# An audio tower on one core: the sort levels of the second edge list placed inside the batches of the first

### What is the reference?

```python
h = tok(x, W)                          # xw * softmax(xw @ W) over 4 frames, summed
h = h + attn(layernorm(h))             # ((x Wa^T)(x Wb^T)^T without its diagonal) (x Wu^T + b) / N, times Wr^T, + x
h = h + ffn(layernorm(h))
# ffn: hh = (x @ W_gat) as 4 heads x 4 experts; every token also has an edge to itself
e = leaky_relu(a_src[src] + a_dst[dst], 0.2)
ee = exp(e - segment_max(e, dst)[dst])
alpha = ee / (segment_sum(ee, dst)[dst] + 1e-16)
agg = segment_sum(hh[src] * alpha[:, :, None], dst) + b_gat
scores = layernorm(agg, gamma, beta).reshape(M, 4, 4).mean(1)
w, topk_i = softmax over the two best of the 4 scores
out = sum over e of g_e * (gelu(x @ W1[e] + b1[e]) @ W2[e] + b2[e])   # g_e is w where e was chosen
```

### What was edited?

- The levels of the second list no longer run by themselves. Level after level is cut into five pieces (`rest_beside`), which stand in front of the waits of main batches 0 to 7. The cuts follow batch 9 and the decoding of the extra edges batch 10.
- The state starts from the self edge alone (`first_state`, beside the sort in rows). The far edges are counted after batch 11 and merged into the state there (`count_far`, `merge_far`).
- An expert slot is four tiles (65 slots). 22 run before the batches, two in each of batches 0 to 7 and four in each later one until all are done. On TensorE they stand between a batch's `given` products and its sums; on ScalarE after the weights' split.
- The normalised tokens lie as pairs of tiles on 128 partitions, so one transpose and one matmul with a two-block `w_ext` serve two tiles.
- Buffers: the row buffers 5 and 6 lie in the arena instead of the tiles `hidden`; the transposed hot matrices have one PSUM bank and one buffer instead of two each, and are made inside their batch instead of at the end of the one before. GpSimd's order of gathers is new.

```diff
@@ -56,9 +56,9 @@
     MC = TB * COLS
     XB = 16
     N_EXTRA = TILES // XB
-    ROWS_OF = (0, 1, 2, 3, 4, 5, 6, 0, 1, 2, 5, 6, 0, 1, 2, 5)
+    ROWS_OF = (0, 1, 2, 3, 4, 5, 6, 0, 1, 2, 0, 1, 2, 0, 1, 2)
+    ARENA_HOT = 7
     EXTRA_AFTER = 12
-    REST_AFTER = 6
...
-    GE = 8
+    GE = 4
     NG = TILES // GE
+    LEVEL_BATCHES = 8
+    CUTS_AFTER = 9
...
         rows = [carve(sort[0], 0, MC, ROW)[0], carve(sort[1], 0, MC, ROW)[0], sb("rows2", [P, MC, ROW])[:],
                 x_rows[:, 0:MC], x_rows[:, MC:2 * MC],
-                carve(hidden[0], 0, MC, ROW)[0], carve(hidden[1], 0, MC, ROW)[0]]
-
-        hot = [turned_x[:, i * MC * P // 2:(i + 1) * MC * P // 2].bitcast(BF16).rearrange("p (c n) -> p c n", n=P)
-               for i in range(2)]
-        hot_t = [turned_x[:, (2 + i) * MC * P // 2:(3 + i) * MC * P // 2].bitcast(BF16)
...
+                carve(arena, 48 * NE * F, MC, ROW)[0], carve(arena, 48 * NE * F + MC * ROW, MC, ROW)[0]]
+
+        hot = [turned_x[:, M // 2 + i * MC * P // 2:M // 2 + (i + 1) * MC * P // 2].bitcast(BF16)
+               .rearrange("p (c n) -> p c n", n=P) for i in range(2)]
+        hot_t_early = arena[:, 56 * NE * F:].bitcast(BF16).rearrange("p (c n) -> p c n", n=P)
+        hot_t_late = turned_x[:, 0:MC * P // 2].bitcast(BF16).rearrange("p (c n) -> p c n", n=P)
         fence = sb("fence", [P, STEP])
...
         EXPERTS = NE * NG + 1
-        EXPERT_ROWS = 12
-
-        def experts_at(k, part):
-            first = EXPERT_ROWS + 3 * (k - LOG_W - 1) + part
-            return range(first, first + 1 + part)
-
-        N_WEIGHTS = 20 + 3 * NE
+
+        SLOTS_AT = [0, 22]
+        for b in range(N_MAIN):
+            SLOTS_AT.append(min(EXPERTS, SLOTS_AT[-1] + (2 if b < LEVEL_BATCHES else 4)))
+
+        def experts_at(b):
+
+            return range(SLOTS_AT[b + 1], SLOTS_AT[b + 2])
+
+        def expert_tiles(n):
+
+            first = 2 * GE * (n // 2) + n % 2
+            return slice(first, first + 2 * GE - 1, 2)
...
                     g.indirect_dma_start(rows[buf][:, c, :], None, table,
@@ -658,11 +665,22 @@
             cut_words_of(1)
             pool.wait_ge(S["table_out"], 64)
             pool.wait_ge(S["src_ready"], 1)
-            for b in range(REST_AFTER):
+            for b in range(CUTS_AFTER + 1):
                 load_rows(b)
 
             pool.wait_ge(S["list_out"], 32)
             cut_words_of(2)
+
+            def extra_keys(n):
+                hold(pool, "extra_at_ready", n + 1)
...
+                                     bass.IndirectOffsetOnAxis(ap=extra_at[:, 0:1], axis=0))\
+                 .then_inc(S["x_keys_in"], 16)
+
+            load_rows(CUTS_AFTER + 1)
+            extra_keys(0)
+            for b in range(CUTS_AFTER + 2, EXTRA_AFTER):
+                load_rows(b)
             pool.wait_ge(S["passes_ready"], 1)
             passes = pool.value_load(sizes_i[0:1, 0:1], min_val=1, max_val=MAX_PASSES)
...
-                if b >= 2:
-                    act.wait_ge(ph.sem("given_done"), n - 1)
                 for j in range(groups):
                     act.wait_ge(ph.sem("hot_turned"), n * groups + j + 1)
-                    copy(hot_t[b % 2][:, j * 8:(j + 1) * 8].rearrange("p c n -> p (c n)"),
-                         pt[0][:, j % 2 * 512:(j % 2 + 1) * 512].bitcast(BF16)).then_inc(ph.sem("hot_t_ready"), 1)
-
-            def batch(ph, b, n, last):
+                    copy(hot_t_of(ph, b)[:, j * 8:(j + 1) * 8].rearrange("p c n -> p (c n)"),
+                         pt[0][:, 512:1024].bitcast(BF16)).then_inc(ph.sem("hot_t_ready"), 1)
+
...
+            def batch(ph, b, n, last):
+
+                levels = ph is MAIN and b < LEVEL_BATCHES
+                turned_l = MISC[0:ph.lanes, 128:128 + STEP // 2].bitcast(BF16)
                 act.wait_ge(ph.sem("logits_turned"), n + 1)
...
+                if levels and b >= 1:
+                    move_up(REST, LOG_W + b)
+                turn_hot(ph, b, n)
...
+                if levels and b >= 1:
+                    move_down(REST, LOG_W + b)
                 act.wait_ge(ph.sem("mid_go"), n + 1)
                 copy(wgt_b[:, 0:ph.cols, SUMS:2 * SUMS], wgt_rest[:, 0:ph.cols]).then_inc(ph.sem("wgt_mid"), 1)
+                if ph is MAIN:
+                    for j in experts_at(b):
+                        expert_slot(j)
                 if not last:
-                    turn_hot(ph, b + 1, n + 1)
+                    pack(ph, b + 1)
+                if levels and b + 1 < LEVEL_BATCHES:
+                    turned(REST, LOG_W + b + 1)
 
...
-                    for i in range(2):
-                        first = g * GE * P + i * 512
-                        ins = t.matmul(pt[2][:, i * 512:(i + 1) * 512], w1_s[:, e, :], xn2_t[:, first:first + 512],
-                                       start=True, stop=True)
-                    ins.then_inc(S["hidden_done"], 1)
+                    n, e = divmod(j, NE)
+                    half = slice(n % 2 * F, n % 2 * F + F)
+                    t.matmul(pt[3][:, 512:512 + GE * P], w1_s[half, e, :],
+                             xn2_t[half, n // 2 * GE * P:(n // 2 + 1) * GE * P], start=True, stop=True)\
+                     .then_inc(S["hidden_done"], 1)
                 if j >= 1:
...
             def turn_hot(ph, b, n):
 
                 hold(pe, ph.lead + "hot_ready", n + 1)
                 groups = ph.cols // 8
                 for j in range(groups):
-                    if b > 0 or j >= 2:
-                        hold(pe, ph.lead + "hot_t_ready", n * groups + j - 1)
+                    if b > 0 or j >= 1:
+                        hold(pe, ph.lead + "hot_t_ready", n * groups + j)
                     for c in range(8):
-                        ins = t.transpose(pt[0][:, j % 2 * 512 + c * P // 2:j % 2 * 512 + (c + 1) * P // 2]
-                                          .bitcast(BF16), hot[b % 2][:, j * 8 + c, :], ident_b[:])
+                        ins = t.transpose(pt[0][:, 512 + c * P // 2:512 + (c + 1) * P // 2].bitcast(BF16),
...
                     ins.then_inc(ph.sem("hot_turned"), 1)
 
-            def batch(ph, b, n, last):
...
                 hold(pe, ph.lead + "logits_packed", 2 * n + 2)
-                t.transpose(pt[1][0:ph.lanes, 0:P], packed[:, 0:ph.lanes], ident[:])
-                t.transpose(pt[1][0:ph.lanes, 128:128 + P // 2].bitcast(BF16), flags[:, 0:ph.lanes], ident_b[:])\
...
                 hold(pe, ph.lead + "top_done", n + 1)
-                t.transpose(pt[1][:, 256:256 + ph.lanes], top[0:ph.lanes, :], ident[0:ph.lanes, 0:ph.lanes])\
+                t.transpose(MISC[:, 256:256 + ph.lanes], top[0:ph.lanes, :], ident[0:ph.lanes, 0:ph.lanes])\
                  .then_inc(ph.sem("top_turned"), 1)
+                turn_hot(ph, b, n)
                 hold(pe, ph.lead + "tops_ready", n + 1)
                 for c in range(ph.cols):
...
-                    ins = t.matmul(pt[2][:, at:at + GCOLS], hot_t[b % 2][:, c, :],
+                    ins = t.matmul(pt[2][:, at:at + GCOLS], hot_t_of(ph, b)[:, c, :],
                                    dests[:, b * ph.tiles + c // ph.per_tile, :], start=True, stop=True)
                 ins.then_inc(ph.sem("given_done"), 1)
+                if levels:
+                    move_down(REST, LOG_W + b)
+                if ph is MAIN:
+                    for j in experts_at(b):
+                        expert_slot(j)
                 hold(pe, ph.lead + "wgt_ready", n + 1)
...
+
+            def first_state():
+
+                link(v.tensor_tensor(own, ext[:, :, HC:ROW], a_dst, ALU.add))
+                mark(v.scalar_tensor_tensor(mtop, own, 0.2, own, ALU.mult, ALU.max))
+                mark(v.tensor_copy(state[:, :, 0:HC], ext[:, :, 0:HC]))
+                mark(v.memset(state[:, :, HC:SUMS], 1.0))
+                mark(v.tensor_copy(lanes_row, iota[:]))
+
+            def split_dests():
+
+                link(v.tensor_copy(dests[:, :, 0:HEADS], a_dst))
+                link(v.tensor_tensor(dest_rest, a_dst, dests[:, :, 0:HEADS], ALU.subtract))
+                link(v.tensor_copy(dests[:, :, 2 * HEADS:3 * HEADS], dest_rest))
+                link(v.tensor_tensor(dests[:, :, 4 * HEADS:5 * HEADS], dest_rest, dests[:, :, 2 * HEADS:3 * HEADS],
+                                     ALU.subtract))
+
+            NEAR_STEPS = {1: cut_rows_near, 4: main_words, 8: main_keys, 9: main_sources, 12: first_state,
+                          14: split_dests, 20: clear_heads}
...
-            count_heads(REST)
-            dve.wait_ge(S["heads_counted"], 2)
+
+            def rest_beside(ph, b, place):
+
+                if ph is not MAIN or b >= LEVEL_BATCHES:
+                    return
+                k = LOG_W + b
+                if b == 0:
+                    if place == "top":
+                        whole_rows_start(REST)
+                        whole_rows(REST, 0, 2)
+                    elif place == "most":
+                        whole_rows(REST, 2, 4)
```

(128 more changed lines are left out.)

418 lines of the change are left out of this document (190 added, 228 removed).

### What does the profiler show before the change?

How to read it: one execution, slowest core, us unless ns; L and a number is a source line. 1 busy time by engine, 2 the same in 40 slices (tenths; PEclk the granted TensorE clock), 3 DMA queues, 4 the chain that set the end, 5 groups by cost and what they waited for, 6 DMA issues and landing times.

```text
span 1505.7 us, 13563 instructions
## 1 busy us (share of the span) xinstructions
PE 695.0 (46%) x4354; PEld 519.3 (34%) x4354; DVE 1091.1 (72%) x2518; ACT 390.4 (26%) x756; POOL 735.3 (49%) x709
## 2 busy tenths in 40 slices
PE   2424465489954896999884000332333311211221
PEld 1324355367743463565553000232322211211111
DVE  7999989897899833666576199666666534687776
ACT  0123333544322221222221000322323311233322
POOL 1665535500000577777003770377777777777400
PEclk9666666555555555555555555555555555555555
DMA  3010110000000101001000100010101010111100
GB/s 114 28 42 28 42 36 36 0 1 1 5 5 19 17 9 8 9 8 9 2 0 18 18 9 1 4 9 9 9 9 10 9 8 9 9 22 15 13 15 14
DMA packets 48057, 23.63 MB, mean 16 GB/s; under 512 B 28931, under 2 KB 46605, under 8 KB 47732
## 3 DMA queue, kind: packets, MB, share of 16 engines
q0 software_dynamic: 18912, 6.76, 5.0%
q1 hardware_dynamic: 20820, 15.37, 3.4%
q10 hardware_dynamic: 8256, 0.66, 0.4%
HBM read 17.61 MB, written 5.12 MB: 15 GB/s over the span
## 4 chain that ended last, share of the span: by engine, by line
DVE 38%; PE 25%; POOL 17%; issue 13%; ACT 5%; DMA 2%; POOLq 0%; DVEq 0%; SPq 0%; ACTq 0%
DVE sort L1280 10%; DVE sort L1279 9%; PE pt L1075 6%; PE pt L1064 6%; POOL hidden L647 6%; POOL sort L647 4%; POOL x_rows L693 4%; POOL rows L647 2%; DVE arena L1386 1%; ACT turned_x L705 1%; DVE arena L1385 1%; PE pt L1041 1%; PE pt L1050 1%; DVE turned_x L1748 1%; ACT xn L705 1%
## 5 line engine op out<-in xcount | busy, mean ns | idle before, releaser
L1279 DVE TENSOR_TENSOR sort<-sort 128x256 f32<-128x256 f32 (+1 forms) x522 | 274.2, 525 | 56.9 <-ACT sort L705 52.4
L1280 DVE TENSOR_TENSOR sort<-sort 128x256 f32<-128x256 f32 (+1 forms) x522 | 271.7, 520 | 0.0
L647 POOL DMA_INDIRECT sort<-table,src_main x192 | 187.0, 974 | 119.2 <-issue 57.9
L647 POOL DMA_INDIRECT hidden<-table,src_main x160 | 154.9, 968 | 143.4 <-ACT arena L705 95.0
L1064 PE MATMUL pt<-turned_x,w_s 64*128 64x512 f32 x128 | 120.9, 1098 | 0.0
L1075 PE MATMUL pt<-w_s,hidden 128*128 128x64 f32 x512 | 117.6, 425 | 0.0
L1075 PEld LDWEIGHTS pt<-w_s,hidden 128*128 128x128 f32 x512 | 111.6, 331 | 13.9 <-issue 13.9
L647 POOL DMA_INDIRECT rows<-table,src_main x96 | 96.3, 1003 | 29.3 <-issue 29.3
L705 ACT ACTIVATE turned_x<-pt 128x1024 bf16<-128x1024 bf16 (+1 forms) x88 | 78.6, 944 | 113.7 <-PE pt L1161 93.8
L963 PE MATMUL pt<-tok_w,arena 128*128 128x128 f32 x256 | 59.2, 425 | 86.4 <-ACT arena L705 86.4
L598 POOL TENSOR_TENSOR arena<-arena 128x512 f32<-128x512 f32 x16 | 27.0, 1688 | 136.5 <-ACT arena L726 136.5
(11 more groups left out here) (363 smaller groups left out, 1577.9 us busy)
## 6 DMA issues: line engine op xcount, KB each, us to landing
arena<-in_x SPq DMA_DIRECT2D x16, 512.0 KB, 4.0
sort<-table,src_main POOLq DMA_INDIRECT x192, 2.4
hidden<-table,src_main POOLq DMA_INDIRECT x160, 2.4
sort<-in_L_ffn_edge_index SPq DMA_DIRECT2D x2, 1024.0 KB, 6.0
rows<-table,src_main POOLq DMA_INDIRECT x96, 2.4
out<-h SPq DMA_DIRECT2D x3, 512.0 KB, 4.1
flat<-turned_x SPq DMA_DIRECT2D x1, 1280.0 KB
flat<-sort SPq DMA_DIRECT2D x2, 512.0 KB, 3.1
```

Source lines behind the costliest of these rows:

```text
L647: g.indirect_dma_start(rows[buf][:, c, :], None, table, bass.IndirectOffsetOnAxis(ap=src_main[:, at:at + 1], axis=0))\
L1279: v.tensor_tensor(lesser, lo, hi, ALU.min).then_inc(S["sorted_ops"], 1)
L1280: v.tensor_tensor(greater, lo, hi, ALU.max).then_inc(S["sorted_ops"], 1)
```

### How fast was the old version?

| | us |
|---|---|
| median of 3 runs (1500.08 to 1507.9) | 1506.66 |
| the profiled execution | 1507.47 |
| its span | 1505.7 |
| VectorE (DVE) busy | 1091.1 (72%) |
| GpSimd (POOL) busy | 735.3 (49%) |
| TensorE (PE) busy | 695.0 (46%) |
| ScalarE (ACT) busy | 390.4 (26%) |

### What happened to the run time?

| | before | after |
|---|---|---|
| median, us | 1503.37 (4 runs, 1491.19 to 1507.9) | 1453.91 (4 runs, 1451.39 to 1456.45) |
| span of the profiled execution | 1505.7 | 1454.1 |
| VectorE busy | 1091.1 | 1086.8 |
| GpSimd busy | 735.3 | 759.1 |
| TensorE busy | 695.0 | 691.3 |

The account below looks back on a forecast made before the run. Gathers at 41 us a batch were to pace the early batches; the first extra batch at 1125 instead of 1251, plus 255 remaining, plus about 50 given back, made 1430 us, range 1378 to 1480.

Parts of the forecast that it names:

- the gain would be about 125 us ahead of the extra edges: Stretch up to the first extra batch: far count and merge end near 1125 us, replacing 1251, a gain of about 125.
- Gathers at 41 us a batch pace the early batches; the eighth ends near 875: Batches with level work: VectorE needs roughly 34 us with waits, gathers 41, beginning at about 510; eighth level ends near 875.
- Counting, cuts and four batches with four slots each end near 1050: Stretch after the eighth batch: counting, cuts and four batches with four half-size expert slots each end near 1050 us.
- Far count and merge, 75 us: Before the extra batches: far count and merge take 60 + 15 us, ending near 1125, where the extra rows are already in.
- about 50 us would be given back behind: Last 255 us: expert slots cost about 10 us in each of three batches, hot matrices 2 to 4 in each of eight.

### Why was the prediction right in its direction and 24 us short in its sum?

The forecast was 1430 us, with a range of 1378 to 1480; measured were 1453.91 against 1503.37 before. A batch here is four tiles of tokens with 32 gathers by GpSimd; twelve run before the extra edges and four behind them, in the last stage. A slot is a piece of expert work that TensorE and ScalarE do. The hot matrices hold zeros and ones and assign a batch's gathered rows to its tokens.

**The main cause.** The kernel is faster because the second list's sort levels run inside the waits of the first eight batches. Alone, the levels took 221 us before the change, together with their expert slots. With the levels put back in one block ahead of the batches, and everything else as changed, the kernel took 1580.7 us, 127 more: there the levels took 179 us, and beside the eight batches they add 53 (311 us instead of 258). That kernel was also 76 us slower than the one before the change, so the rest of the change costs time when taken together, and the gain is what the place of the levels brings beyond that. Beside a batch that no gather holds, a level costs little: such a batch took 33 us with two expert slots and no level, and 36 us with both or with the level alone, although the level is some 18 us of VectorE's work (256 us busy in the eight batches with levels, 111 without). That work stands where VectorE waited: 111 us of waits for TensorE's products and sums over eight batches without levels became 16 with them. The Trainium skill (Perfetto Trace Analysis, section Optimization Strategy) says that stages with different limiting engines may gain from being interleaved; this trace agrees for the first eight batches.

**That the gain would be about 125 us ahead of the extra edges.** The first extra batch was forecast at 1125 us instead of 1252, and started at 1146: 106 us were gained, not 125. These 21 us are most of the missing 24, and three terms of the sum make them up.

- *Gathers at 41 us a batch pace the early batches; the eighth ends near 875.* It ended at 889, 14 us later. Batches 1 to 4 were paced by their own chain at 36 us, where 34 had been put: a level was 18 us of VectorE's work and a batch's own work 14, not 16 and 12. The gathers held only batches 5 to 7, where VectorE waited 22 us for rows. That they did is shown by a pause of 23 us put in front of the gathers of batch 5: the kernel took 24 us more. The term that was too small is the gathers' pace: 45 us for each of batches 3 to 8, not 41, some 20 us up to batch 7. By luck half of that was hidden, because the gathers began at 500 us and not at 510.
- *Counting, cuts and four batches with four slots each end near 1050, 175 us behind the eighth, which is about the gathers' pace for four batches.* They took 180 us and ended at 1069, so the size was nearly right, but the gathers were not the reason. With the gathers of batches 7 to 11 left out the kernel took 1447.4 us, 6 less, and batches 8 to 11 were as long as ever. With the 43 expert slots inside the batches left out it took 1398.4 us, and batches 8 to 11 were 22 us shorter in all. A batch with four slots took 41 us by its own chain, which happens to be the gathers' pace, and the counting and the cuts came on top of two of them, some 8 us each.
- *Far count and merge, 75 us.* They took 77. They lie on the path: with 52 us of the count taken away the kernel took 1433.6 us, 20 less, and then waited for the extra rows.

**That about 50 us would be given back behind.** It was 55: 5 in the extra batches, 50 in the last stage (189 to 239 us). The forecast split was 10 us in each of three batches for the slots, and 2 to 4 us in each of eight for the hot matrices turned inside the batch. With the slots moved out of the last batches the last stage took 205 us and the kernel 1434.4, so the slots are 35 us (13, 13 and 8 in three batches), not 30. VectorE's wait for the sums in the last stage went from 42.1 to 6.9 us by that, which is what it is in the kernel before (waits from 1317 us on: total us, times, longest):

```profile
DVE xn L1838 <- PE pt L1189: 6.9, 4, 1.7
...
DVE most L1775 <- PE pt L1176: 4.7, 4, 1.2
```

The other 15 us of the last stage go with the hot matrices, though no run put their turning back. The turning now stands before the products with them in TensorE's order, and VectorE's wait for these products (`most`) is 28.3 us in the changed kernel where these rows have 4.7, so 24 us more. A wait of the merges for ScalarE, 8 us in all before, is gone, and that leaves 16, about 4 us in each of four batches. In the extra batches the wait for `most` grew from 3.0 to 10.5 us, which covers their 5.

How slots hold a batch is to be read from VectorE's timeline of batch 12 (start, length, line, what; in brackets the idle time before and what ended it):

```profile
1267.33 0.22 DVE L1914 TENSOR_TENSOR state<-state,fade 128x64 f32<-128x64 f32 x1
1282.89 0.41 DVE L1920 TENSOR_REDUCE xn<-pt 128x80 f32<-128x240 f32 x1 [15.34 <-PE pt L1208]
```

and from TensorE's of the same time:

```profile
1261.65 1.06 PE L1079 MATMUL pt<-turned_x,w_s 64*128 64x512 f32 x1
...
1268.53 2.07 PE L1079 MATMUL pt<-turned_x,w_s 64*128 64x512 f32 x2 [3.60 <-ACT hidden L834]
...
1272.75 2.07 PE L1079 MATMUL pt<-turned_x,w_s 64*128 64x512 f32 x2
...
1276.97 2.07 PE L1079 MATMUL pt<-turned_x,w_s 64*128 64x512 f32 x2
...
1281.05 1.81 PE L1208 MATMUL pt<-xn,turned_x 128*128 128x60 bf16 x32
```

The first slot starts early, and the second needs ScalarE's Gelu, which stands behind the batch's own work in ScalarE's order. So three of four slots, 4.2 us each, run after the weights are ready, and the sums (L1208) stand behind them in TensorE's order. In the eight early batches the same wait is filled with the level's last piece; in the late ones VectorE idles 15 us. That the slots would stand before the sums and come late was foreseen for the last batches and overlooked for batches 8 to 11, where the gathers were taken for the pace. The hot matrices were overlooked there too: VectorE's wait for `most` is 28.1 us over these four batches, 7 us each, where a batch of the kernel before has 1.2.

**What is not separated.** The sort of the first list ends 11 us sooner. In that stretch (285 to 476 us) VectorE's waits for ScalarE fell from 19.6 to 7.5 us, and the only part of the change that acts there is the nodes as pairs of tiles; no run changed that part alone. So how much of the 11 us is due to it stays open.

### What carries over to other kernels?

Work of another stage is nearly free where it stands in front of a wait of the engine that has it, and costs time where it stands in the queue of an engine that others wait for: two expert slots cost nothing in a batch with a level, and four cost 13 us in a batch where nothing filled VectorE's wait for the sums. When two things could pace a stage (here a queue of gathers and a chain of waits), take the pace of each from rows, per batch, with the work that the change adds, and let the larger count. And when a block is dissolved into later stages, look for what is left over at the end, because that is where there is nothing more to fill with.

### What did the runs show of the hardware that was not expected?

A gather on GpSimd takes 0.95 us while VectorE is idle or reads PSUM, and mostly 1.03 to 1.16 us beside comparisons of two SBUF tiles; six gathers, each at the end of one of batches 1 to 7, took 3.94 us. GpSimd's timeline at the end of batch 6:

```profile
835.07 1.04 POOL L654 DMA_INDIRECT sort<-table,src_main  x1 [0.30 <-issue]
...
837.82 3.94 POOL L654 DMA_INDIRECT sort<-table,src_main  x1 [0.30 <-issue]
842.06 0.95 POOL L654 DMA_INDIRECT sort<-table,src_main  x1 [0.30 <-issue]
```

and VectorE's:

```profile
836.83 0.41 DVE L1302 TENSOR_TENSOR sort<-sort 128x256 f32<-128x256 f32 x1
...
841.31 0.42 DVE L1303 TENSOR_TENSOR sort<-sort 128x256 f32<-128x256 f32 x1
841.65 0.40 DVE L1920 TENSOR_REDUCE xn<-pt 128x80 f32<-128x240 f32 x1
```

From 836.83 to 841.65 VectorE runs fourteen comparisons without a gap, and the gather ends just as the first instruction that reads PSUM begins. With the slower single ones this is the 45 us a batch instead of 41. The Trainium skill (SBUF — State Buffer, section Who interferes with whom) says that a VectorE instruction with two SBUF inputs contends with a GpSimd instruction that reads SBUF, and that the order of issue decides who blocks. The held gather is in line with this, but that it is the cause is not shown: at the end of batch 2 no gather beside the same fourteen comparisons was held, and with the levels in a block ahead of the batches the gathers beside runs of up to 32 comparisons took at most 1.33 us. Why only these six are held was not tried.
